# A two-layer decoder kernel: the cross attention's bank uses in another order, a 97-column maximum row, routing weights in two f16 parts, and stream pieces at new places

## The chip, the core and the metric

One core of one Trainium2 chip. TensorE (PE), VectorE (DVE), ScalarE (ACT), GpSimd (POOL) and SyncE (SP, which starts the DMAs) each follow a queue of their own and wait for each other by semaphores. PE reads its operands from SBUF and writes to PSUM, which has eight banks of 512 f32 columns by 128 partitions. The metric is device microseconds for one launch, the median of the runs given.

## The reference

Eight batches of 256 tokens of width 128 go through two post-norm decoder layers; the context of a batch has 1601 keys of 96 channels.

```python
x = _layernorm(x + _L0_attn_ref(x, ...))        # 16 heads of 8, rope, causal
x = _layernorm(x + _L0_xattn_ref(x, ctx_768, ctx_768, ...))   # one head, 1601 keys, no mask
x = _layernorm(x + _L0_ffn_ref(x, ...))         # 32 experts, 8 chosen, one shared
x = _layernorm(x + _L1_attn_ref(x, ...))        # 16 heads of 8, relative positions, causal
x = _layernorm(x + _L1_xattn_ref(x, ctx_768, mask_BxS2_bk0, ...))  # 12 heads of 64, 1601 keys
x = _layernorm(x + _L1_ffn_ref(x, ...))         # 8 small experts
...
# _L0_ffn_ref: the routing
scores = jax.nn.sigmoid(h @ gate_w.T)
sc = scores + gate_bias
group_scores = jax.lax.top_k(sc.reshape(-1, G, E // G), 2)[0].sum(-1)
gidx = jax.lax.top_k(group_scores, TKG)[1]      # 4 of 8 groups; the others are set to 0
tki = jax.lax.top_k(masked, TOPK)[1]
tkw = jnp.take_along_axis(scores, tki, axis=1)
tkw = tkw / (tkw.sum(-1, keepdims=True) + 1e-20) * SCALE
combine = (jax.nn.one_hot(tki, E, dtype=tkw.dtype) * tkw[..., None]).sum(1)
g = jax.nn.silu(jnp.einsum('th,eih->tei', h, w_gate))
u = jnp.einsum('th,eih->tei', h, w_up)
routed = jnp.einsum('tei,ehi->th', g * u * combine[:, :, None], w_down)
...
# _L1_xattn_ref: the cross attention
scores = jnp.einsum('bqhd,bkhd->bhqk', q, k) / jnp.sqrt(jnp.float32(DH))
scores = jnp.where(key_padding_mask[:, None, None, :], -jnp.inf, scores)
out = jnp.einsum('bhqk,bkhd->bqhd', jax.nn.softmax(scores, axis=-1), v).reshape(b, tq, INNER)
return out @ Wo.T + bo
```

## The kernel before, in words

A batch passes through five **fronts**, one after the other: the first self attention (called SA0 here, 33 pieces), the one-head context attention (23), the experts (35), the second self attention (SA1, 33), and the last small-experts layer (`last_ffn`, 10 pieces, run two batches later). The cross attention of layer 1 is the longest part. It is not run as a front: it is the **stream**, 12 heads of 7 key pairs with two pieces for each pair, 168 pieces. While the fronts of batch b run, the stream of batch b−1 runs between them: first the last three heads of batch b−2 (heads 9 to 11, `CUT` = 9), then the first nine heads of batch b−1. The point where these meet, at the end of head 9's fifth pair, is called the **join** here: the tokens of the next batch are transposed (L664), copied by ACT (L1188, L1189), their low parts made by DVE (`tokens_low`, L1856), and from then on the next batch's heads can be projected.

On every engine one function, `run`, writes the program. It takes the pieces of a front in turn, and ahead of each piece it puts as many stream pieces as a hand-written table says. The same table serves PE, DVE, ACT and POOL, so each engine meets the pieces in the same order:

```python
for n in ahead[k]:
    for _ in range(n):
        next(stream)
    next(front)
```

`AHEAD[0]` is batch 0, where the stream places are filled by 32 pieces that fold weights; `AHEAD[1]` is batch 1; `AHEAD[2]` is the loop over batches 2 to 7 (two batches in a turn of the loop); `AHEAD[3]` is what the last `last_ffn` runs beside. Then the last three heads of batch 7 run alone. There is no other scheduler: every engine works strictly in the order written.

One head h of the stream:

- `project` (L896 to L898): three products give the folded query of the head, 99 rows, in bank 4; ACT (`query`, L1290) and DVE (`query_low`, L1833) take it out in two f16 parts, `xq_h` and `xq_l`.
- six `part_max` (L903, one 512-column product each, in bank 0 or 4 by `PART_BANK`) and the rest (L909), each reduced by DVE (L1811, L1817) to `xmax_x`; `highest` (L1827) makes their negated maximum `xneg_x` in f16.
- `max_row` (L917) turns `xneg_x` into a row by two products with one stationary column each; ACT (`row`, L1284) copies the row to partition 96 of `xq_h`, where the score product adds it.
- for each of seven key pairs p: `scores` (L936 to L938, bank 1 or 2), ACT's exponential (L1298), POOL's low part `xp_l` (L1451), and `values` (L954 to L956, bank 3). A pair's first piece holds its scores, its second the values of the pair two places before.
- at the end of a head ACT takes the sums out (L1308), PE turns them (`turn`, L964), ACT copies (`xo_x`, L1316), PE applies the head's output matrix (`output_and_rest`, L976, bank 0), DVE adds to the residual (L1839, L1842).

The **routing** of the experts: PE makes the logits (L1091), ACT the sigmoid, then DVE works through a chain of small operations (L1943 to L2014: group scores, ranks by comparisons, MAX8 and MATCH_REPLACE8) and writes `comb`, the 32 weights of each token. PE transposes it (L1130). DVE splits the transposed weights in three bf16 parts, stacked on 96 partitions (`comb3`, seven operations L2019 to L2030). PE then spreads them: 16 times two products with a 0/1 matrix `sel3b` (L1110), which ACT copies out (L1423). Between the first up-projection and L1130 lie five of the front's piece borders, where the table may put stream pieces.

In SA1, DVE reduces the score products of eight head pairs to row maxima (`smax`, L1733), works on the near positions and writes `nms` (L1755), for which PE waits at L758.

## Time and profile before

| | us |
|---|---|
| median of 3 runs | 1982.89 |
| lowest, highest | 1979.07, 1995.48 |
| the profiled execution | 1990.81 |
| its span | 1988.8 |
| PE busy in it | 1791.2 |
| DVE, ACT, POOL busy | 1186.0, 903.1, 1007.1 |
| granted PE clock, mean (1 is full speed) | 0.906 |

The profiled execution is one run with the profiler on; its span is the time from the first to the last instruction, and 2.0 us lie around it. "Busy" counts the time in which an engine had an instruction in work. The granted clock is a share of the full 2.4 GHz; a value of 0.5 over a stretch means that PE ran at 1.2 GHz in it, and a value between means that it did so in part of it.

### The profile page before, as it was taken

Reading aid. Unit: us, or ns where it says so; the run is one execution under the profiler, and the core shown is the slowest. Engines: PE = TensorE matmul, PEld = TensorE weight load, DVE = VectorE, ACT = ScalarE, POOL = GpSimd, SP = SyncE. Lnnn points to the kernel's source line nnn. Section 1 sums busy time; section 2 is a strip of 40 time slices with the busy share of each in tenths; the row PEclk is TensorE's granted clock in tenths of the full one; section 3 lists DMA queues with packets and bytes.
Section 4 is the critical chain, followed back from the end, with each engine's and each line's share of the span. In section 5 each row is a group of like instructions: output and inputs, shape, how many; then the busy total and the mean of one; then the engine's idle time right before and its main releaser. Section 6 shows DMA issues by size and latency. Waiting matters only on the chain.

```text
span 1988.8 us, 50289 instructions
## 1 busy us (share of the span) xinstructions
PE 1791.2 (90%) x19768; PEld 1373.8 (69%) x19768; DVE 1186.0 (60%) x3121; ACT 903.1 (45%) x1883; POOL 1007.1 (51%) x1088
## 2 busy tenths in 40 slices
PE   5687889899999999999999999989999998999996
PEld 3444477577786777677776777867776777767875
DVE  5354457655675557755676556755577556765553
ACT  2522354345544454345444455434543454444443
POOL 2402363548545664356634584355643576355664
PEclk6675699889998999999998999999999999989998
DMA  6100000001000010000100010000100000000000
GB/s 188 28 1 1 4 26 1 1 2 30 4 2 1 2 29 4 1 4 5 29 2 1 2 29 4 2 3 2 29 4 2 2 2 4 2 1 2 2 2 6
DMA packets 24141, 23.26 MB, mean 12 GB/s; under 512 B 16266, under 2 KB 22132, under 8 KB 23412
## 3 DMA queue, kind: packets, MB, share of 16 engines
q1 hardware_dynamic: 23892, 19.89, 3.8%
q8 instruction: 163, 2.67, 0.5%
q14 instruction: 86, 0.70, 0.1%
HBM read 18.83 MB, written 1.05 MB: 10 GB/s over the span
## 4 chain that ended last, share of the span: by engine, by line
PE 61%; DVE 15%; issue 12%; POOL 7%; ACT 5%; SPq 0%; DVEq 0%; POOLq 0%; DMA 0%; ACTq 0%
PE ps L936 5%; PE ps L938 5%; PE ps L937 5%; PE ps L903 4%; PE ps L954 4%; POOL xp_l L1451 4%; PE ps L955 4%; PE ps L956 3%; PE ps L1115 3%; DVE xmax_x L1811 2%; POOL pr_l L1451 2%; DVE smax L1733 2%; PE ps L976 2%; PE ps L744 2%; PE ps L774 1%
## 5 line engine op out<-in xcount | busy, mean ns | idle before, releaser
L1451 POOL TENSOR_TENSOR xp_l<-xp 128x512 f16<-128x512 f32 (+1 forms) x672 | 659.8, 985 | 723.4 <-ACT xp L1298 722.1
L1298 ACT ACTIVATE xp<-ps 128x512 f32<-128x512 f32 (+1 forms) x672 | 379.8, 565 | 522.4 <-PE ps L938 449.1
L1811 DVE TENSOR_REDUCE xmax_x<-ps 128x1 f32<-128x512 f32 x576 | 391.9, 686 | 271.4 <-PE ps L903 263.2
L1451 POOL TENSOR_TENSOR pr_l<-pr 128x512 f16<-128x512 f32 (+1 forms) x248 | 250.7, 1033 | 108.0 <-ACT pr L1250 104.1
L954 PE MATMUL ps<-cx_tok,xp 128*128 128x97 f16 (+1 forms) x1248 | 196.5, 211 | 1.3 <-ACT oq L1308 0.7
L954 PE MATMUL ps<-c_tok,xp 128*128 128x97 f16 (+1 forms) x1248 | 197.1, 211 | 0.4
L955 PE MATMUL ps<-c_tok,xp 128*128 128x97 f16 (+1 forms) x1248 | 196.5, 211 | 0.0
L956 PE MATMUL ps<-c_tok,xp_l 128*128 128x97 f16 (+1 forms) x1248 | 196.5, 210 | 0.0
L955 PE MATMUL ps<-cx_tok,xp 128*128 128x97 f16 (+1 forms) x1248 | 195.9, 210 | 0.0
L956 PE MATMUL ps<-cx_tok,xp_l 128*128 128x97 f16 (+1 forms) x1248 | 195.7, 210 | 0.0
L936 PE MATMUL ps<-xq_h,c_hl 99*128 99x256 f16 (+1 forms) x624 | 177.1, 284 | 1.4 <-ACT xq_h L1284 1.4
L938 PE MATMUL ps<-xq_h,c_hl 96*128 96x256 f16 (+1 forms) x624 | 177.5, 284 | 0.0
L937 PE MATMUL ps<-xq_l,c_hl 99*128 99x256 f16 (+1 forms) x624 | 176.3, 283 | 0.0
L938 PE MATMUL ps<-xq_h,cx_hl 96*128 96x256 f16 (+1 forms) x624 | 174.7, 280 | 0.0
L936 PE MATMUL ps<-xq_h,cx_hl 99*128 99x256 f16 (+1 forms) x624 | 174.5, 280 | 0.0
L937 PE MATMUL ps<-xq_l,cx_hl 99*128 99x256 f16 (+1 forms) x624 | 173.4, 278 | 0.0
L1733 DVE TENSOR_REDUCE smax<-ps 128x2 f32<-128x512 f32 (+1 forms) x192 | 123.7, 686 | 54.3 <-PE ps L744 52.4
L1250 ACT ACTIVATE pr<-ps 128x512 f32<-128x512 f32 x192 | 104.2, 595 | 77.8 <-PE ps L781 77.6
L903 PE MATMUL ps<-c_hl,xq_h 99*128 99x512 f16 x288 | 116.5, 407 | 22.0 <-DVE xmax_x L1811 12.0
L954 PEld LDWEIGHTS ps<-cx_tok,xp 128*128 128x128 bf16 (+1 forms) x1248 | 124.3, 100 | 10.7 <-issue 5.8
L954 PEld LDWEIGHTS ps<-c_tok,xp 128*128 128x128 bf16 (+1 forms) x1248 | 124.7, 100 | 10.1 <-issue 4.6
L903 PE MATMUL ps<-cx_hl,xq_h 99*128 99x512 f16 x288 | 114.0, 396 | 18.1 <-DVE xmax_x L1811 9.7
(365 smaller groups left out, 4452.6 us busy)
## 6 DMA issues: line engine op xcount, KB each, us to landing
ct<-in_ctxT SPq DMA_DIRECT2D x8, 600.4 KB
raw_tok<-in_ctx SPq DMA_DIRECT2D x8, 576.0 KB
c_wg<-in_wg SPq DMA_DIRECT2D x1, 1088.0 KB, 7.3
c_wu<-in_wu SPq DMA_DIRECT2D x1, 1088.0 KB, 9.5
c_wd<-in_wd SPq DMA_DIRECT2D x1, 1088.0 KB, 4.9
xin<-in_x SPq DMA_DIRECT2D x8, 128.0 KB, 2.1
out<-ys SPq DMA_DIRECT2D x8, 128.0 KB, 1.9
c_wd<-in_sel SPq DMA_DIRECT2D x1, 768.0 KB
```

Of the source, the lines that this page charges most:

```text
L903: mm(bank(PART_BANK[q], P, 0, n), xq_h[:, h, t * P:(t + 1) * P], contexts[b.odd].h[:, k0:k0 + n], start=True, stop=True).then_inc(xa_x[1]. ...
L936: mm(o, c.h[:, cols], xq_h[:, h, :], start=(j == 0), stop=False, skip_group_check=True)
L937: mm(o, c.h[:, cols], xq_l[:, h, :], start=False, stop=False, skip_group_check=True)
L938: m = mm(o, c.l[:, cols], xq_h[0:DC, h, :], start=False, stop=True, skip_group_check=True)
L954: mm(o, xp_high(n, k_, q0, P), c.tok_h[0:k_, kt, :], start=ends[0] and j == 0 and t == 0, stop=False, skip_group_check=True)
L955: mm(o, xp_high(n, k_, q0, P), c.tok_l[0:k_, kt, :], start=False, stop=False, skip_group_check=True)
L956: m = mm(o, xp_l[0:k_, n % 3, q0:q0 + P], c.tok_h[0:k_, kt, :], start=False, stop=ends[1] and j == 1, skip_group_check=True)
L1250: fn(pr[:, g % RING, :], bank(6 + g % 2), ACT.Exp, scale=SA_SCALE).then_inc(sa_e[i].sem, 1)
L1298: fn(xp_slot(i, n)[0:k_, 0:w], bank(first_bank + n % 2, k_, 0, w), ACT.Exp, scale=scale).then_inc(xa_e[i].sem, 1)
L1451: sub = lambda out, a, b_: nc.gpsimd.tensor_tensor(out, a, b_, ALU.subtract)
L1733: red(smax[:, t, heads[0]:heads[-1] + 1:LANES], tiles(bank((6, 7, 5)[g % 3]), (t + 1) * P), AX.X, ALU.max).then_inc(sa_xd[i].sem, 1)
L1811: red(cross.xmax[:, t, c:c + 1], bank(PART_BANK[q], P, 0, PARTS[c][1]), AX.X, ALU.max).then_inc(xa_xd[1].sem, 1)
```

## The change

1. **Stream.** `PART_BANK` goes from `[4, 0, 0, 4, 0, 4]` to `[0, 4, 0, 4, 0, 4]`. `STREAM_PARTS` is replaced by two tables, for parts at the first and at the second piece of a pair; six parts a head as before. `project` and `max_row` go from the first piece of pair 6 to the second piece of pair 5. `output_and_rest` goes ahead of the values in the second piece of pair 4. At the join the transposes, ACT's copies and DVE's `tokens_low` go from the second piece of pair 4, or the first of pair 5, to the first piece of pair 4; PE waits for `xl_ready` at `project` in the second piece of pair 5 and no longer at the part in the first.
2. **Maximum row.** `xneg` gets 97 columns for each 128 queries, all zero but column 96. The two products of a `max_row` have 97 stationary columns in place of one, and the row comes out on partition 96. Two zero fills come into DVE's setup.
3. **Routing weights.** Two f16 parts on 64 partitions in place of three bf16 parts on 96. The weights are scaled up by 1024 on the way and down in ACT's copy. ACT writes the high part from PSUM, one DVE subtraction writes the low part. In the routing chain one comparison and one product become one instruction.
4. **Tables.** All of `AHEAD` is new. In the loop the pieces ahead of SA0, context, `last_ffn`, experts and SA1 were 41, 25, 13, 52 and 37; they are 41, 27, 12, 46 and 40, and two come after the last front piece. Context attention in batch 0 gets three waits on things loaded and made long before.

```diff
-STREAM_PARTS = [[(1, 2)], [(1, 3)], [(1, 4)], [(1, 5)], [], [(2, 0)], [(2, 1)]]
-PART_BANK = [4, 0, 0, 4, 0, 4]
+PARTS_FIRST = {0: (1, 1), 1: (1, 2), 3: (1, 5), 6: (2, 0)}
+PARTS_SECOND = {1: (1, 3), 2: (1, 4)}
+PART_BANK = [0, 4, 0, 4, 0, 4]
...
-                self.xneg = sb("xneg" + c, [P, QT], F16)
+                self.xneg = sb("xneg" + c, [P, QT, DC + 1], F16)
...
-             2: [2, 1, 0, 3, 3, 0, 2, 3, 3, 0, 0, 1, 5, 2, 0, 2, 0, 2, 2, 2, 3, 0, 2, 1, 1, 0, 4, 1, 2, 1, 0, 0, 2, 0, 2],
+             2: [0, 3, 0, 0, 0, 3, 1, 3, 2, 1, 1, 2, 2, 0, 3, 0, 1, 0, 2, 0, 1, 2, 0, 2, 1, 0, 2, 0, 3, 2, 3, 2, 1, 2, 1],
...
-                    m = mm(bank(4, 1, SEQ + t * P, P), cross.xneg[:, t:t + 1], ident16[:], start=opens and t == 0, stop=True, skip_group_check=True)
+                    m = mm(bank(4, DC + 1, SEQ + t * P, P), cross.xneg[:, t, :], ident16[:], start=opens and t == 0, stop=True, skip_group_check=True)
...
-                elif q == 3:
                     bn, hn = b.next_head(h + 1)
-                    if bn is None:
-                        pe.wait_ge(xa_mc[1].sem, xa_mc[1].at(b, h))
-                    else:
+                    if bn is not None:
                         pe.wait_ge(xa_ql[1].sem, xa_ql[1].at(bn, hn + 1))
-                elif q:
-                    pe.wait_ge(xa_xd[1].sem, xa_xd[1].at(b, 7 * h + (2, 3, 4)[(2, 4, 5).index(q)]))
+                else:
+                    pe.wait_ge(xa_xd[1].sem, xa_xd[1].at(b, 7 * h + q - 1))
                 part_max(b, h, q)
...
+                        side_part(b, h, PARTS_FIRST, p)
+                        if joins and p == 4:
+                            pe.wait_ge(xa_xd[1].sem, xa_xd[1].at(b, 7 * (h + 1) + 6))
+                            transposes(b.plus(1), 4)
                         scores(b, h, p)
...
                         yield
-                        if joins and p == 4:
-                            pe.wait_ge(xa_xd[1].sem, xa_xd[1].at(b, 7 * (h + 1) + 6))
-                            transposes(b.plus(1), 4)
+                        side_part(b, h, PARTS_SECOND, p)
+                        bn, hn = b.next_head(h + 1)
+                        if p == 4:
+                            prev = (b, h - 1) if h > 0 else (b.plus(-1), XH - 1) if not b.known(0) else (b, None)
+                            if prev[1] is not None or bn is not None:
+                                output_and_rest(*prev, bn, hn)
+                        if p == 5 and bn is not None:
+                            pe.wait_ge(xa_xd[1].sem, xa_xd[1].at(bn, 7 * hn + 6))
+                            b3, h3 = b.next_head(h + 3)
+                            if b3 is not None:
+                                if joins:
+                                    pe.wait_ge(xl_ready.sem, xl_ready.at(b.plus(1), 1))
+                                project(b3, h3)
+                            max_row(bn, hn, b3 is None)
                         if n >= 2:
                             values(b, *divmod(n - 2, NPAIR))
...
+                act.wait_ge(me_ct.sem, me_ct.at(b, 1))
+                nc.scalar.copy(comb2[0:NE, :], bank(7, NE, 0, SEQ)).then_inc(me_ch.sem, 1)
...
-                step(ts(g1[:, 5, :, :], g1[:, 4, :, :], 4.0, None, ALU.is_lt))
-                settle()
-                yield
-                step(tt(msk[:].rearrange("p t (g c) -> p (t g) c", c=NE // NG), sc[:].rearrange("p t (g c) -> p (t g) c", c=NE // NG),
-                        over(gg[:, 5, :], NE // NG), ALU.mult))
+                yield
+                step(stt(msk[:].rearrange("p t (g c) -> p (t g) c", c=NE // NG), over(gg[:, 4, :], NE // NG), 4.0,
+                         sc[:].rearrange("p t (g c) -> p (t g) c", c=NE // NG), ALU.is_lt, ALU.mult))
...
-                dve.wait_ge(me_ct.sem, me_ct.at(b, 1))
-
-                step(v.tensor_copy(combt[:], bank(7, NE, 0, SEQ)))
-                settle()
-                step(v.tensor_copy(comb3[0:NE, :], combt[:]))
-                settle()
-                step(tt(combt[:], combt[:], comb3[0:NE, :], ALU.subtract))
-                settle()
-                step(v.tensor_copy(combm[:], combt[:]))
-                settle()
-                v.tensor_copy(comb3[NE:2 * NE, :], combm[:])
-                step(tt(combt[:], combt[:], combm[:], ALU.subtract))
-                settle()
-                v.tensor_copy(comb3[2 * NE:, :], combt[:]).then_inc(me_c3.sem, 1)
+                dve.wait_ge(me_ch.sem, me_ch.at(b, 1))
+                tt(comb2[NE:, :], bank(7, NE, 0, SEQ), comb2[0:NE, :], ALU.subtract).then_inc(me_c3.sem, 1)
```

What the tables and the moved lines make of the order is shown at three places of the loop's first batch. The words in brackets are the semaphores that an instruction waits for.

The join on DVE, before. `smax` are SA0's row maxima, L1817 to L1842 the stream's rest, maximum and head sum, L1851 the residual, and L1856 is `tokens_low`.

```order
L1733 TENSOR_REDUCE smax<-ps 128x4 [waits sa_x0]
L1817 TENSOR_REDUCE xmax_x<-ps 128x2 [waits xa_x1]
L1827 TENSOR_REDUCE xneg_x<-xmax_x 128x2 [waits xa_mr1]
L1839 RECIPROCAL xr_x<-ps 128x2 [waits xa_f1]
L1842 SCALAR_TENSOR_TENSOR res_x<-ps,xr_x,res_x 128x128 [waits dve_step]
L1842 SCALAR_TENSOR_TENSOR res_x<-ps,xr_x,res_x 128x128
L1851 TENSOR_TENSOR res_x<-xsx,c_x1bo 128x256 [waits xs_ready5,xs_ready4]
L1856 TENSOR_TENSOR xq_in<-ps,xq_in 128x256 [waits xt_ready4]
```

The same stretch after the change, where L1871 is `tokens_low`:

```order
L1740 TENSOR_REDUCE smax<-ps 128x4 [waits sa_x0]
L1871 TENSOR_TENSOR xq_in<-ps,xq_in 128x256 [waits xt_ready4]
L1740 TENSOR_REDUCE smax<-ps 128x2 [waits sa_x0]
L1832 TENSOR_REDUCE xmax_x<-ps 128x2 [waits xa_x1]
L1842 TENSOR_REDUCE xneg_x<-xmax_x 128x2 [waits xa_mr1]
L1854 RECIPROCAL xr_x<-ps 128x2 [waits xa_f1]
L1857 SCALAR_TENSOR_TENSOR res_x<-ps,xr_x,res_x 128x128 [waits dve_step]
L1866 TENSOR_TENSOR res_x<-xsx,c_x1bo 128x256 [waits xs_ready5,xs_ready4]
```

`tokens_low` has moved ahead of the rest, the maximum, the head sum and the residual, and two more row maxima of SA0 now stand behind it.

The end of the routing on DVE, before: L2014 finishes `comb`, L1811 is a stream part, L2019 to L2030 are the three bf16 parts, L2034 begins the experts' own work.

```order
L2014 TENSOR_SCALAR comb<-comb,wsum 128x32
L1811 TENSOR_REDUCE xmax_x<-ps 128x1 [waits xa_x1]
L2019 COPY combt<-ps 32x256 [waits me_ct]
L2021 CAST comb<-combt 32x256 [waits dve_step]
L2023 TENSOR_TENSOR combt<-combt,comb 32x256 [waits dve_step]
L2025 CAST combm<-combt 32x256 [waits dve_step]
L2027 COPY comb<-combm 32x256 [waits dve_step]
L2028 TENSOR_TENSOR combt<-combt,combm 32x256
L2030 CAST comb<-combt 32x256 [waits dve_step]
L2034 SCALAR_TENSOR_TENSOR gu<-qk,ps 128x256 [waits me_tn]
```

After:

```order
L2024 TENSOR_SCALAR comb<-comb,wsum 128x32 [waits dve_step]
L2024 TENSOR_SCALAR comb<-comb,wsum 128x32
L1818 TENSOR_REDUCE xmax_x<-ps 128x1 [waits xa_x1]
L2028 TENSOR_TENSOR comb<-ps,comb 32x256 [waits me_ch]
L2032 SCALAR_TENSOR_TENSOR gu<-qk,ps 128x256 [waits me_tn]
```

Seven operations have become one, which waits for ACT's copy (`me_ch`); two stream parts, of which one is shown, now stand ahead of it in place of one.

The middle of the routing on DVE, from the last rank comparison to the sum of the chosen weights, before:

```order
L1973 TENSOR_TENSOR gr<-gr,c_before 128x64
L1811 TENSOR_REDUCE xmax_x<-ps 128x1 [waits xa_x1]
L1833 SCALAR_TENSOR_TENSOR xq_l<-ps,a_c,xq_h 99x256 [waits xa_qh1]
L1811 TENSOR_REDUCE xmax_x<-ps 128x1 [waits xa_x1]
L1977 TENSOR_TENSOR gr<-gr 128x128
...
L1811 TENSOR_REDUCE xmax_x<-ps 128x1 [waits xa_x1]
L1984 TENSOR_TENSOR msk<-sc,g 128x64
...
L2003 TENSOR_TENSOR comb<-rep,sg 128x64 [waits dve_step]
L1811 TENSOR_REDUCE xmax_x<-ps 128x1 [waits xa_x1]
L2006 TENSOR_REDUCE wsum<-comb 128x2
```

After:

```order
L1985 TENSOR_TENSOR gr<-gr,c_before 128x64
L1989 TENSOR_TENSOR gr<-gr 128x128 [waits dve_step]
...
L1994 SCALAR_TENSOR_TENSOR msk<-g,sc 128x64 [waits dve_step]
...
L2002 MAX v<-msk 128x8 x2
L1818 TENSOR_REDUCE xmax_x<-ps 128x1 [waits xa_x1]
...
L2013 TENSOR_TENSOR comb<-rep,sg 128x64 [waits dve_step]
L1818 TENSOR_REDUCE xmax_x<-ps 128x1 [waits xa_x1]
L2016 TENSOR_REDUCE wsum<-comb 128x2
```

Of four stream parts and one `query_low` inside the routing two parts are left. On PE the stream pieces between the first up-projection and the transposes of `comb` go from eleven to seven.

## Rows read from the trace of the kernel before

**Rows 1.** Stretches of the span: busy time (instructions) by engine, PE clock, DMA share.

```profile
647.00:878.00 231.00, 213.43 (x2458) 167.12 (x2457) 144.85 (x380) 110.67 (x236) 124.98 (x136) 0.95 0.03 9
1798.00:1958.00 160.00, 153.68 (x1914) 128.50 (x1912) 84.35 (x204) 75.86 (x163) 97.91 (x104) 0.99 0.01 3
```

**Rows 2.** PE's waits, whole span: total us, times, longest us.

```profile
PE ps L903 <- DVE xmax_x L1811: 21.7, 14, 2.4
PE ps L758 <- DVE nms L1755: 20.6, 8, 3.7
PE ps L737 <- DVE smax L1733: 15.8, 32, 0.6
PE ps L903 <- DVE xq_in L1856: 14.2, 7, 2.1
PE ps L1110 <- DVE comb L2030: 12.7, 8, 2.0
PE ps L1130 <- DVE comb L2014: 5.9, 8, 4.8
```

**Rows 3.** The timeline around one join: start, duration, instruction, idle time before.

```profile
659.30 0.39 ACT L1189 ACTIVATE xq_in<-ps 128x256 f16<-128x256 f32 x1
...
661.60 0.41 DVE L1856 TENSOR_TENSOR xq_in<-ps,xq_in 128x256 f16<-128x256 f32 x1
662.07 0.39 PE L903 MATMUL ps<-cx_hl,xq_h 99*128 99x512 f16 x1 [1.97 <-DVE xq_in L1856]
```

**Rows 4.** The stretch behind that join, columns as in rows 1.

```profile
662.00:672.00 10.00, 9.93 (x73) 5.73 (x74) 6.12 (x11) 2.62 (x5) 2.08 (x2) 0.66 0.01 2
```

**Rows 5.** SA1's row maxima and what follows, as stretches.

```profile
599.00:605.50 6.50, 5.12 (x50) 2.81 (x49) 5.94 (x13) 1.06 (x2) 1.04 (x1) 1.00 0.00 0
605.50:616.00 10.50, 8.24 (x67) 4.94 (x66) 8.24 (x15) 1.52 (x3) 2.08 (x2) 0.67 0.01 2
616.00:623.00 7.00, 6.65 (x46) 4.46 (x47) 4.18 (x13) 2.58 (x6) 2.25 (x3) 0.53 0.00 0
```

**Rows 6.** The routing of one batch on DVE, first and last operation.

```profile
522.62 0.42 DVE L1943 TENSOR_TENSOR qk_l<-ps,qk_h 128x256 f16<-128x256 f32 x1 [0.70 <-ACT qk_h L1410]
...
533.17 0.68 DVE L1811 TENSOR_REDUCE xmax_x<-ps 128x1 f32<-128x512 f32 x1
...
536.52 1.05 DVE L2030 CAST comb<-combt 32x256 bf16<-32x256 f32 x1
```

**Rows 7.** The same stretch on PE, behind the transposes of `comb`.

```profile
533.54 0.21 PE L954 MATMUL ps<-cx_tok,xp 128*128 128x97 f16 x1
...
534.07 0.67 PE L976 MATMUL ps<-g_mat,xo_x 97*128 97x129 f32 x4
...
534.64 0.38 PE L903 MATMUL ps<-cx_hl,xq_h 99*128 99x512 f16 x1
534.86 0.27 PE L936 MATMUL ps<-xq_h,cx_hl 99*128 99x256 f16 x1
...
535.52 0.21 PE L954 MATMUL ps<-cx_tok,xp 65*128 65x97 f16 x1
...
537.63 0.61 PE L1110 MATMUL ps<-comb,sel3b 96*128 96x256 bf16 x4 [1.69 <-DVE comb L2030]
```

**Rows 8.** PE's waits in 1798 to 1958, the last heads alone.

```profile
PE ps L896 <- DVE xmax_x L1811: 2.0, 10, 0.2
PE ps L903 <- DVE res_x L1842: 2.0, 11, 0.3
```

**Rows 9.** Weight loads in 1880 to 1960: busy us, mean ns, idle before.

```profile
L898 PEld LDWEIGHTS ps<-xq_in,am_h 128*99 128x99 f16 x6 | 0.8, 126 | 0.0
...
L917 PEld LDWEIGHTS ps<-ident,xneg_x 128*1 128x1 f16 x16 | 0.7, 81 | 1.7 <-issue 1.1 <-DVE xmax_x L1811 0.5
```

**Rows 10.** DVE's groups by line and shape: busy us, mean ns, idle before.

```profile
L1671 DVE TENSOR_SCALAR nr_x<-mv_x 128x2 f32<-128x2 f32 x8 | 18.8, 2344 | 0.3
...
L1671 DVE TENSOR_SCALAR nr_f<-mv_f 128x2 f32<-128x2 f32 x40 | 8.2, 204 | 1.4
```

More of the change, by code:

```diff
@@ L832, in context_attention @@
                 c = contexts[b.odd]
+                if b.known(0):
+                    pe.wait_ge(loaded, 16 * len(loads))
+                    pe.wait_ge(made, SETUP)
+                    pe.wait_ge(unfolded, 2)
                 transposes(b, 1)
@@ L850, in context_attention @@
                 for t in range(QT):
-                    m = mm(bank(5, 1, t * P, P), front.xneg[:, t:t + 1], ident16[:], start=(t == 0), stop=True, skip_group_check=True)
+                    m = mm(bank(5, DC + 1, t * P, P), front.xneg[:, t, :], ident16[:], start=(t == 0), stop=True, skip_group_check=True)
                 m.then_inc(xa_mr[0].sem, 1)
@@ L982, in stream_part @@
             def stream_part(b, h, q):
[L984 to L988 removed]
+                if q == 0:
                     if h >= 3:
@@ L1027, in cross_start @@
                 yield
-                pe.wait_ge(xa_mc[1].sem, xa_mc[1].at(b, 1))
-                for q in range(2):
-                    stream_part(b, 1, q)
+                stream_part(b, 1, 0)
                 yield
@@ L1377, in cross_steps @@
                             turned(b.plus(-1), XH - 1, NPAIR * h + p)
-                        if h == CUT and p == 4 and not b.known(NB - 1):
-                            stream(b.plus(1), 4)
                         yield
@@ L1422, in experts @@
                         act.wait_ge(me_cb.sem, me_cb.at(b, k + 1))
-                        fn(spread(k), bank(7 - 2 * (k % 2)), ACT.Copy, scale=1.0 / UP ** 2).then_inc(me_cc.sem, 1)
+                        fn(spread(k), bank(7 - 2 * (k % 2)), ACT.Copy, scale=1.0 / (UP ** 2 * SHARE_UP)).then_inc(me_cc.sem, 1)
                         if k % 2:
@@ L1563, in _ @@
             v.memset(nms[:], 0.0).then_inc(dve_self, 1)
+            for side in (front, cross):
+                v.memset(side.xneg[:], 0.0).then_inc(dve_self, 1)
             v.memset(spread_h[:], 0.0).then_inc(dve_self, 1)
@@ L1811, in reduce_part, with side_part @@
                 red(cross.xmax[:, t, c:c + 1], bank(PART_BANK[q], P, 0, PARTS[c][1]), AX.X, ALU.max).then_inc(xa_xd[1].sem, 1)
+            def side_part(b, h, where, p):
+                if p in where:
+                    ahead, q = where[p]
+                    bn, hn = b.next_head(h + ahead)
+                    if bn is not None:
+                        reduce_part(bn, hn, q)
             def reduce_rest(b, h):
@@ L1897, in cross_start @@
                 yield
-                for q in range(2):
-                    reduce_part(b, 1, q)
+                reduce_part(b, 1, 0)
                 yield
@@ L1906, in cross_steps @@
                     for p in range(NPAIR):
-                        if h == CUT and p == 5 and not b.known(NB - 1):
+                        side_part(b, h, PARTS_FIRST, p)
+                        if h == CUT and p == 4 and not b.known(NB - 1):
                             tokens_low(b.plus(1))
-                        for ahead, q in STREAM_PARTS[p]:
-                            bn, hn = b.next_head(h + ahead)
-                            if bn is not None:
-                                reduce_part(bn, hn, q)
                         yield
+                        side_part(b, h, PARTS_SECOND, p)
                         bn, hn = b.next_head(h + 1)
@@ L1927, in cross_steps @@
                         bn, hn = b.next_head(h + 3)
-                        if p == 6 and bn is not None:
+                        if p == 5 and bn is not None:
                             query_low(bn, 1, hn)
```

71 lines of the change are left out of this document (29 added, 42 removed), and 26 rows, old and new, of the table AHEAD.

## The prediction

> **What bounds the kernel now.** I read the stretches first [rows 1]. In one loop batch, 231 us, PE is busy for 213.4 us while DVE, the next, is at 144.9: PE sets the time. Two things are to be won there. One is PE's idle time, 231.0 − 213.4 = 17.6 us a batch. The other is the clock: 0.95 on average, so at most (1 − 0.95) × 231 = 11.6 us are lost by running part of the time at 1.2 GHz. With the stream alone, 1798 to 1958, the clock is 0.99 and PE busy for 153.7 of 160 us: what the stream alone loses is small, and the losses come where fronts and stream meet. The second view is the list of PE's waits [rows 2]; it names DVE nearly everywhere. Divided by the batches: 21.7 us for the stream's part maxima, of which the longest, 2.4 us, comes back in every loop batch; 2.6 us for `nms`; 0.5 us for each `smax`; 2.0 us at each of seven joins; 1.6 us for the three-part shares. Last I looked at stretches around the long waits for their clock: 0.66 in the 10 us behind a join [rows 4], 0.67 and 0.53 in the 17.5 us around SA1's row maxima and `nms` [rows 5].
>
> **The join.** Before, `tokens_low` runs at 661.60 behind the rest, the maximum, the head sum and the residual, and the part that waits for it begins 0.47 us later, after 1.97 us of idling [rows 3]. ACT's second copy had ended at 659.30 + 0.39 = 659.69, so DVE's queue alone costs 1.9 us. After the change `tokens_low` stands before that work, and PE's first user is `project` in the second piece of pair 5. Between the new transposes and that user PE has the scores of pairs 4 and 5, one values block and an output with its rest. From one stretch [rows 7]: a part takes 534.86 − 534.64 = 0.22 us, scores 535.52 − 534.86 = 0.66, a values block 534.07 − 533.54 = 0.53, an output with its rest 534.64 − 534.07 = 0.57. That makes 0.66 + 0.66 + 0.53 + 0.57 = 2.4 us without any front piece. The chain needs the two copies, about 0.8 us at 0.39 each, about 0.4 before the first of them, the low parts and their 0.47, and one reduction of 0.68 that DVE may be in: 2.35 us at most. So I take the wait as gone: −2.0 × 7 = −14 us. The moved copies put about 0.8 us ahead of one exponential on ACT, which is busy for 110.7 of 231 us, and what waits behind `tokens_low` on DVE are two of SA0's row maxima; I cost both at nothing, and at 0.5 us a batch (one `smax` wait) if DVE meets the copies early.
>
> The clock behind a join gives (1 − 0.66) × 10 = 3.4 us. With the wait gone PE has no gap there that the rows show, so I take this back too: −3.4 × 7 = −24, with an end at nothing.
>
> **The shares.** Seven DVE operations, from behind the reduction at 533.17 to the end of L2030 at 537.57, some 3.8 us, become one subtraction of the kind that takes 0.41 us and an ACT copy of about 0.4. PE waited 1.69 us of them at 537.63 [rows 7] and 12.7 us in all [rows 2]. What L1110 waits for is now 0.4 + 0.4 and up to two stream reductions on DVE, 1.4 us, over about 2 us of PE work (the values, the output, the part and the scores of [rows 7] are 535.52 − 533.54 = 2.0): −13. Down to 64 partitions L1110 streams the same columns: nothing.
>
> **The routing ahead of the shares.** Here the new table works against the kernel. DVE's chain ran from 522.62 to 533.17 [rows 6], 10.55 us, with four stream reductions and one `query_low`, about 3.1 us, inside: its own work is about 7.4 us. It now loses an operation (0.25) and holds two reductions (1.3): about 8.5 us. PE has seven stream pieces in place of eleven: four values blocks, three scores and four parts, 4 × 0.53 + 3 × 0.66 + 4 × 0.22 = 4.9 us. The eleven, with five values, six scores, five parts, a projection, a maximum row and a turn, were about 8.4; PE waited about 0.9 there ((21.7 − 7 × 2.4 + 5.9 − 4.8) / 7, [rows 2]), which leaves 1.2 for the up-projection and the like. So PE has 6.1 us of work and waits some 2.4 us, where it waited 0.9: **+1.5 a batch, +12 us** over eight, between nothing (front pieces under way) and +3 a batch.
>
> **SA1.** The table puts nine stream pieces in place of four between the row maxima and five in place of three before `nms`. Two more pieces cover 0.66 + 0.53 = 1.2 us of the 2.6: −1.1 × 6 = −7. Of the two slow stretches, (1 − 0.67) × 10.5 = 3.5 us and (1 − 0.53) × 7 = 3.3, I take one as gone, since the first of them has PE busy for only 8.24 of 10.5 us and that is where five pieces go: −3.4 × 6 = −20, between nothing and −40.
>
> **Borders that lose their cover.** SA0's second piece and its late ones (1, 2, 1 before; 0, 1, 0 now) have less or nothing ahead of them: three places at one `smax` wait each, 0.5 us, +1.5. SA1's second, its `near` and its second score pair: +1.7. The up and down loop of the experts goes from 24 stream pieces to 17, over waits of some 0.5: +1.2. Together +4.4 × 6 = **+26 us**, from +5 (the other engines are early) to +40.
>
> **The stream itself.** Alone, `project` and `part` wait about 0.2 us each a head, 4.0 us in all [rows 8]: the query bank is now freed by a part reduced two pairs earlier and the rest comes one values block earlier, so −4. `max_row` has PE's scores, values and `project` ahead of it, at least 1.5 us, over a reduction and a maximum on DVE; ACT's `row` stays ahead of `query`. The **97-column row**: the two products stream 128 columns as before, and only the weight load can differ, 126 ns for a 99-column one against 81 for one column [rows 9]. 192 loads by 0 to 45 ns are 0 to 8.6 us; loads overlap with products, so I take +3. The added zero fills, two in the setup, and the waits in batch 0, for things long there, I cost at nothing, since DVE's fills run while weights are still on the way, and at 1 us otherwise.
>
> **What stays.** The 2.4 us wait for a part maximum comes back each batch from `nr_x`, a small DVE operation that takes 2344 ns on average where the same shape takes 204 as `nr_f` [rows 10]. The stream piece that holds it stands at the same place of the context front before and after, so I leave it: nothing, or −2.4 × 7 = −17 if POOL is out of step with it.
>
> The Trainium skill, in "SBUF — State Buffer", section "Who interferes with whom", says why such an operation can be long: a copy, cast or tensor_scalar on DVE in its two-port form shares a port pair with GpSimd, and whoever comes second is blocked entirely. The row of `nr_x` fits that, and so does the 1.05 us of the cast L2030. By that rule the new subtraction, with one input from PSUM and one from SBUF, cannot be blocked, and the sum for the shares has no upper tail from it.
>
> **The sum**, against the profiled execution of 1990.8: −14 − 24 − 13 + 12 − 7 − 20 + 26 − 4 + 3 = −41, so 1950. That execution lies 0.4% above the median, 1982.9; 2.06% off the median gives **1942 us**. Without the two clock terms the sum is +3: the waits that go and those that come are about equal, and the forecast is in truth that the clock comes back.
>
> **The rivals.**
> *No change.* The slow stretches move instead of vanishing: the routing's 2.4 us wait and the uncovered borders bring the slow clock behind them as the join's wait did. Then −24 and −20 fall away: 1983 + 3 = 1986. For it speaks that waits are moved, not removed; against it that at the join both a wait and its cause go. To it belongs that the join's change doesn't do what it says, because the copies or the transposes come late themselves: +5.4 × 7 = 38 on the forecast, 1980.
> *Slower.* One more step of the same price: besides the stretches of now, the routing and SA0's bare borders each get one of 3.4 us in every batch. From the 1986 of the last case that is 6.8 × 6 = +41, so 2027. It decides from one such stretch a batch: 1986 + 20 = 2006 is slower by over 1%. The place would be the routing and the stretch behind it, where PE now has 6.1 us of work for 8.5. Against it speaks that before the change waits of about 1 us in the routing did not put a long slow stretch there.
> *More.* Both of SA1's slow stretches go (−20), and the bare borders cost only +5 (−21): 1942 − 41 = 1901; with the blocked `nr_x` out of step 17 less.
>
> **How the numbers follow.** A measurement of this kernel tells about 1%, 20 us, from no change. The forecast, 1915 to 1963, gets 0.52; more than that 0.13; no change 0.21; slower 0.14. So faster 0.65. The range leaves about 0.1 at either end: 1897 to 1998, which takes in the bounds of the routing (+12, +24 against +12), the borders and SA1.
>
> **What the profile after would show.** Right: no wait of `project` for `xq_in` above 0.3 us at the joins, clock near 1 behind them; PE's wait for the shares gone, its wait for `comb` at 2 to 2.5 us in each batch; the wait for `nms` nearer 1.5; a loop batch of about 226 us. Wrong: stages whose clock stays at 0.95 with their slow stretches behind the routing; `smax`, `near` and `xt_f` waits that add up to more than 5 us a batch; a wait at L917 in every head. What would upset it most is the clock, since 44 of the 82 us that I forecast as gains hang on where it falls, and the rows show only where it fell before.

## The result and the profile after

The median fell from 1986.72 us (four runs of before, 1979.07 to 1995.48) to **1884.08 us** (four runs, 1883.22 to 1893.43): ratio 0.9486, interval 0.9442 to 0.9531. That is 5.1% less, where 2.1% was forecast, and below the range. The profiled execution took 1884.16 us, its span is 1882.4.

The stretches of the changed kernel, columns as in [rows 1]: a loop batch, the last heads alone, and a long stretch for the clock.

```profile
617.00:835.00 218.00, 202.25 (x2458) 163.12 (x2458) 141.05 (x372) 111.19 (x234) 124.53 (x136) 0.99 0.03 9
1700.00:1855.00 155.00, 153.86 (x2014) 135.82 (x2012) 87.66 (x210) 81.35 (x171) 102.69 (x109) 1.00 0.01 3
250.00:1850.00 1600.00, 1499.75 (x18167) 1218.10 (x18167) 1021.72 (x2677) 814.73 (x1719) 914.92 (x993) 0.99 0.03 8
```

The long stretch of before:

```profile
250.00:1850.00 1600.00, 1485.48 (x16940) 1163.11 (x16941) 999.02 (x2604) 759.07 (x1611) 859.29 (x929) 0.94 0.03 7
```

A loop batch takes 218 us in place of 231 [rows 1]. PE is busy about as long in the 1600 us, but with 18167 products in place of 16940: it works faster, not more often. The clock explains most of that, 0.99 in place of 0.94: (1 − 0.94) × 1600 = 96 us lost before, 16 now.

PE's waits after, the list that answers to [rows 2]:

```profile
PE ps L908 <- DVE xmax_x L1818: 29.2, 28, 1.8
...
PE ps L775 <- ACT pr L1253: 9.7, 19, 0.7
PE ps L738 <- DVE smax L1740: 9.0, 19, 1.0
PE ps L1103 <- DVE qk_l L1955: 8.0, 6, 1.3
...
PE ps L680 <- ACT xt_f L1194: 7.5, 8, 3.5
...
PE ps L1118 <- DVE h L2041: 6.2, 11, 0.6
PE ps L1133 <- DVE comb L2024: 5.5, 4, 2.5
PE ps L775 <- DVE slots L1773: 5.4, 14, 0.5
...
PE ps L683 <- ACT xt_f L1194: 4.9, 8, 0.7
...
PE ps L759 <- DVE nms L1762: 3.7, 2, 2.5
```

The waits for `xq_in` and for the shares are gone; the wait for `nms` is 3.7 us in place of 20.6, none of it in the loop batches; new are many short ones. All in all PE idles 1882.4 − 1700.5 = 181.9 us, where it was 1988.8 − 1791.2 = 197.6. So the waits brought 16 us of the 106; the other 90.7 are PE's busy time, 1791.2 − 1700.5.

The join after, which answers to [rows 3]:

```profile
628.41 0.44 PE L665 MATMUL ps<-c_ident,xsx 128*128 128x128 f32 x2
...
629.15 0.39 ACT L1192 ACTIVATE xq_in<-ps 128x256 f16<-128x256 f32 x1
629.71 0.41 DVE L1871 TENSOR_TENSOR xq_in<-ps,xq_in 128x256 f16<-128x256 f32 x1
...
632.42 0.31 PE L901 MATMUL ps<-xq_in,am_h 128*99 128x256 f16 x1
```

`tokens_low` ends at 630.12, and `project` (L901) comes 2.3 us later without waiting for it.

### The profile page after: what moved, and what is told of

It reads as the page before. It is cut to its first block, busy times and chain, and to the rows that moved or that the text cites. A ratio compares the mean times of both kernels' runs of the same rounds, so it can differ in the third digit from the quotient of the medians.

```text
span 1882.4 us, 50260 instructions
## 1 busy us (share of the span) xinstructions
PE 1700.5 (90%) x19768; PEld 1343.9 (71%) x19768; DVE 1158.8 (62%) x3067; ACT 913.1 (49%) x1891; POOL 1003.5 (53%) x1088
## 4 chain that ended last, share of the span: by engine, by line
PE 72%; DVE 13%; ACT 7%; issue 5%; POOL 3%; SPq 0%; DVEq 0%; DMA 0%; ACTq 0%; POOLq 0%
PE ps L941 6%; PE ps L943 6%; PE ps L908 6%; PE ps L942 6%; PE ps L959 5%; PE ps L960 5%; PE ps L961 5%; PE ps L1118 3%; PE ps L981 2%; DVE smax L1740 2%; DVE xmax_x L1818 2%; POOL pr_l L1456 2%; PE ps L782 2%; PE ps L775 1%; PE ps L745 1%
## 5 line engine op out<-in xcount | busy, mean ns | idle before, releaser
L1818 DVE TENSOR_REDUCE xmax_x<-ps 128x1 f32<-128x512 f32 x576 | 387.0, 685 | 184.6 <-PE ps L908 178.6
L959 PE MATMUL ps<-cx_tok,xp 128*128 128x97 f16 (+1 forms) x1248 | 192.0, 208 | 0.6 <-POOL xp_l L1456 0.6
L959 PE MATMUL ps<-c_tok,xp 128*128 128x97 f16 (+1 forms) x1248 | 192.3, 209 | 0.0
L961 PE MATMUL ps<-c_tok,xp_l 128*128 128x97 f16 (+1 forms) x1248 | 191.7, 207 | 0.0
L960 PE MATMUL ps<-c_tok,xp 128*128 128x97 f16 (+1 forms) x1248 | 191.5, 208 | 0.0
L960 PE MATMUL ps<-cx_tok,xp 128*128 128x97 f16 (+1 forms) x1248 | 191.2, 208 | 0.0
L961 PE MATMUL ps<-cx_tok,xp_l 128*128 128x97 f16 (+1 forms) x1248 | 191.2, 207 | 0.0
L943 PE MATMUL ps<-xq_h,c_hl 96*128 96x256 f16 (+1 forms) x624 | 172.2, 276 | 0.0
L941 PE MATMUL ps<-xq_h,c_hl 99*128 99x256 f16 (+1 forms) x624 | 172.0, 276 | 0.0
L942 PE MATMUL ps<-xq_l,c_hl 99*128 99x256 f16 (+1 forms) x624 | 170.8, 274 | 0.0
L960 PEld LDWEIGHTS ps<-cx_tok,xp 128*128 128x128 bf16 (+1 forms) x1248 | 122.9, 98 | 14.0 <-issue 0.9
L959 PEld LDWEIGHTS ps<-cx_tok,xp 128*128 128x128 bf16 (+1 forms) x1248 | 122.2, 98 | 6.8 <-issue 2.5
```

What stands on the lines that cost most here:

```text
L941: mm(o, c.h[:, cols], xq_h[:, h, :], start=(j == 0), stop=False, skip_group_check=True)
L942: mm(o, c.h[:, cols], xq_l[:, h, :], start=False, stop=False, skip_group_check=True)
L943: m = mm(o, c.l[:, cols], xq_h[0:DC, h, :], start=False, stop=True, skip_group_check=True)
L959: mm(o, xp_high(n, k_, q0, P), c.tok_h[0:k_, kt, :], start=ends[0] and j == 0 and t == 0, stop=False, skip_group_check=True)
L960: mm(o, xp_high(n, k_, q0, P), c.tok_l[0:k_, kt, :], start=False, stop=False, skip_group_check=True)
L961: m = mm(o, xp_l[0:k_, n % 3, q0:q0 + P], c.tok_h[0:k_, kt, :], start=False, stop=ends[1] and j == 1, skip_group_check=True)
```

## The experiments

Ratios are against runs of the kernel before on the same chip, with a 95% interval in brackets; the changed kernel's is 0.9486. Differences of two ratios are given in us of about 1990. "The clock" of a run is the granted clock of 250 to 1850 us.

**Tables alone** (e1), the new `AHEAD` in the kernel before. 

> The kernel before with the new tables alone (and the three waits of batch 0): stream pieces keep their old inner order, the shares stay in three parts. Theory A, the placement of stream pieces decides where the slow clock falls: most of the gain is here, 1890 to 1920 us, and the PE clock of loop batches is 0.97 or more. Theory B, the stream's own reordering (join, bank order, where project stands) gives the gain and the tables were only fitted to it: 1960 to 2000 us, clock near 0.95, the wait for xq_in still about 2 us a join. My forecast's sum without clock, routing +12, SA1 -7 and borders +26 against the shares not changed, would give about 2000.

Ratio 1.0026 (1.0002 to 1.0051). Theory A as it stood falls: no gain. The clock did rise, 0.94 to 0.96, but PE idled 1987.0 − 1764.3 = 222.7 us, 25 more than before.

**All but the tables** (e2), the changed kernel with the old `AHEAD`. 

> The changed kernel with the tables of before. Theory A: a small gain, the join (-14), the shares (-13) and the heads alone (-4), some 1950 us, clock at most 0.96. Theory B: 1885 to 1910, clock 0.97 or more in the loop batches. If neither alone gives much (both above 1950), the two need each other.

Ratio 0.9800 (0.9775 to 0.9824), 1943 us, clock 0.96. Theory B falls too: the stream's reordering without the tables gives 40 us of the 102. The time is near the 1950 that theory A had for this run, but theory A had put the rest of the gain on the tables alone, which e1 refutes.

**Shares alone** (e3): the lines of part 3 of the diff in the kernel before. 

> Of the change only the routing weights in two f16 parts and the fused comparison. My sum's term: -13 us, so 1970, the wait for comb at the shares gone. If the slow stretches that follow the shares in some batches go too (3.4 us long at half clock, or 6.8, three or four of them): up to 10 us more, 1960. If the wait only moves to the next user: 1980.

Ratio 0.9913 (0.9882 to 0.9945), 17 us. The wait for the shares is gone, but PE idles only 7 us less in all (1962.7 − 1772.5 = 190.2); the clock is 0.96 for 0.94.

**Row alone** (e4): the lines of part 2. 

> Of the change only the 97-column maximum row. My term: +3 us, between 0 and +8.6 (192 loads of 97 columns by up to 45 ns more than one column): 1983 to 1992. A loss over 10 us would say that the loads lie on the path; a gain would say that the one-column form cost something that its rows do not show.

Ratio 0.9878 (0.9837 to 0.9919): a gain of 24 us where I had a small loss. The timeline on PE around one maximum row in the kernel before, with one column:

```profile
263.36 0.27 PE L898 MATMUL ps<-xq_in,am_h 128*99 128x256 f16 x1
263.56 0.27 PE L917 MATMUL ps<-ident,xneg_x 128*1 128x128 f16 x2
263.77 0.28 PE L936 MATMUL ps<-xq_h,c_hl 99*128 99x256 f16 x1
```

The same place with 97 columns:

```profile
262.90 0.27 PE L898 MATMUL ps<-xq_in,am_h 128*99 128x256 f16 x1
263.00 0.28 PE L917 MATMUL ps<-ident,xneg_x 128*97 128x128 f16 x2
263.12 0.27 PE L936 MATMUL ps<-xq_h,c_hl 99*128 99x256 f16 x1
```

Read the starts, not the durations: a product of 256 columns follows the one before it 0.11 us later, as L936 to L938 do. With one column the row begins 0.20 us after the product before it, and the scores begin 0.21 us after the row, whose two products need 0.11. With 97 it is 0.10 and 0.12. One column costs 0.19 us a head, 0.09 to 0.1 on either side. 96 heads and 8 rows of the context attention make 104 × 0.19 = 20 us, an estimate from this one place; the other heads' rows at the full clock have the same starts, and PE idles no less than before in this run (1968.6 − 1766.5 = 202.1 us).

**64 columns** (e12):

```diff
+                self.xneg = sb("xneg" + c, [P, QT, 64], F16)
...
+                    m = mm(bank(4, 64, SEQ + t * P, P), cross.xneg[:, t, :], ident16[:], ...)
```

> The kernel before with 64 stationary columns in place of one in the maximum row; the row comes out on partition 0 as before. If only a very narrow weight costs the 93 ns on either side: start differences of 109 and 112 ns as with 97 columns and 18 us less, 1965 on this chip. If any weight of at most half the array costs them: 202 and 205 as with one column, and no change.

```profile
263.20 0.27 PE L898 MATMUL ps<-xq_in,am_h 128*99 128x256 f16 x1
263.40 0.30 PE L917 MATMUL ps<-ident,xneg_x 128*64 128x128 f16 x2
263.63 0.28 PE L936 MATMUL ps<-xq_h,c_hl 99*128 99x256 f16 x1
```

Sixty-four columns cost as much as one, 0.20 and 0.23. So PE pays on both sides of weights of 1 or of 64 columns between weights of 97 to 128; with 97 it doesn't. The Trainium skill, "TensorEngine Tiling (Array Packing)", section "Key Properties", has the rule: "Changing tiling mode (not just tile) drains the TensorE". The rows would fit it if the narrow weights ran in another mode than the wide ones; the page doesn't say that they do, and no run here shows the mode. The ratio was 0.9921 (0.9886 to 0.9956) all the same, with the clock at 0.96 for 0.94 and the waits of [rows 2] nearly unchanged: some 16 us that no term of mine covers. It is a warning: a gain of this size can come from the clock alone, so the 17 us of e3 and the 24 us of e4 don't by themselves prove their terms. The 20 us of the row rest on the starts.

**Parts undone in the changed kernel**: the row with one column (e6). 

> The changed kernel with the one-column maximum row again. In the trace of before the products around a one-column row start 202 ns after the projection and let the scores start 205 ns later; with 97 columns it was 109 and 112. If that is a price of changing the width of the weights, it comes back in each of 96 heads: 96 x 0.19 = +18 us, 1902. If the gain of the row alone came through the clock instead, it would not return here, where the clock is nearly full: 1884 to 1888.

Ratio 0.9684 (0.9630 to 0.9738), 39 us more: twice the 20, and the clock fell from 0.99 to 0.96.

Three-part shares (e7). 

> The changed kernel with the three bf16 parts and the unfused comparison again. Seven DVE operations of 3.8 us in place of one and a copy: under the new table PE has about as much work there as before, so the wait for comb returns at 1.6 us or a little more, 8 times: +13 to +20. Theory C adds a slow stretch behind it in some batches, up to 3.4 x 8 = 27: 1897 to 1930. Theory D: 1897 to 1904.

Ratio 0.9581 (0.9528 to 0.9633), 19 us more; the wait for the shares is back with 13.2 us in all, the clock is 0.98. PE idles 8 us more (1903.7 − 1713.7 = 190.0). The products that spread the shares show one thing more. In the changed kernel they have 64 rows, here 96. First the changed kernel, then this run:

```profile
515.15 0.21 PE L961 MATMUL ps<-cx_tok,xp_l 128*128 128x97 f16 x1
515.29 0.61 PE L1113 MATMUL ps<-comb,sel 64*128 64x256 f16 x4
515.83 0.28 PE L941 MATMUL ps<-xq_h,cx_hl 99*128 99x256 f16 x1
```

```profile
523.68 0.21 PE L962 MATMUL ps<-cx_tok,xp_l 128*128 128x97 f16 x1
523.73 0.60 PE L1114 MATMUL ps<-comb,sel3b 96*128 96x256 bf16 x4
524.17 0.28 PE L942 MATMUL ps<-xq_h,cx_hl 99*128 99x256 f16 x1
```

Four products with 64 rows begin 0.14 us after the product before them and hold the next one 0.54 us; with 96 rows it is 0.05 and 0.44. That is 0.19 us again, as for the narrow columns. The number type differs too, f16 and bf16, so that the rows are the cause is a reading and not shown. The trace of the changed kernel has 28 such groups in batches 1 to 7, about 5 us in all.

The join at its old pieces (e5). 

> The changed kernel with the join's transposes, copies and low parts back at their old pieces. Theory C, a wait of about 2 us on PE brings a slow-clock stretch behind it: the wait for xq_in is back at up to 2 us a join, and slow stretches of 3.4 to 6.8 us behind it, +14 to +35 us, 1898 to 1919. Theory D, the slow clock follows the kind of work of a stretch and not the gap: +14 at most, no new slow stretches behind the joins. If the new table's SA0 pieces cover the wait: no change, and the join's move was not needed.

Ratio 0.9588 (0.9515 to 0.9662), 20 us more with an interval that nearly reaches none. The list of PE's waits of this run:

```profile
PE ps L901 <- DVE xq_in L1871: 5.1, 7, 0.9
```

Only 0.7 us of waiting comes back at a join, where theory C had 2.0, and the clock in the 10 us behind each of the seven joins stays 1.00. So this run is nearest to the third case, and it can't tell what a wait of 2 us would do here. PE's first user of the tokens is still `project`, a piece later than the part of before, and that seems to cover most of the wait by itself. Where the 20 us come from stays open: in the profiled run PE idles 1.4 us more and is busy 11.9 us more.

**The old stream order under the new tables** (e9): new tables, shares and row in the kernel before. 

> New tables, two-part shares and 97-column row, with the stream's inner order of before (banks, parts, project and join). If the tables need the new stream order: the waits that the tables alone brought (the part that waits for query_low 28 us in all, for the head sum 9, project for a part 10) stay, and the time is the one of the tables alone less the row's 20 to 40 and the shares' 17 to 25: 1925 to 1955. If row and shares were what the tables needed: 1885 to 1905.

Ratio 0.9882 (0.9830 to 0.9935), 1969 us, above both forecasts. So with the same tables, shares and row the stream's order alone is worth 0.9882 − 0.9486, 79 us. PE's waits there:

```profile
PE ps L907 <- DVE xq_l L1841: 27.4, 9, 4.2
PE ps L907 <- DVE xq_in L1864: 14.2, 7, 2.1
```

With the old order a part needs the bank that `query_low` empties, and the new table puts that `query_low` into the routing on DVE, behind most of its chain: 4.1 to 4.2 us in each of the six loop batches. The old order's parts and the new table don't fit each other; with the new order this wait is nearly gone. The idle time is the smaller share of the 79 us: PE idles 1963.8 − 1759.1 = 204.7 us, 23 more than in the changed kernel, and the rest is busy time, with the clock at 0.96 for 0.99.

**One old table in the changed kernel**: SA1's row (e15). 

> The changed kernel with the old table row for SA1 in the loop (37 pieces in place of 40, the three others come after the last front piece). My terms for SA1 were -7 for the wait for nms, -20 for its slow stretch and +10 for its bare borders: the time goes up by 10 to 27 us, 1895 to 1912, and the wait for nms is back at 2.6 us a batch. If the clock there depends on other things: +0 to +7.

Ratio 0.9631 (0.9588 to 0.9673), 29 us more. Two stretches of it:

```profile
728.00:748.50 20.50, 20.19 (x121) 13.90 (x121) 8.02 (x21) 9.00 (x19) 4.76 (x5) 0.50 0.00 1
...
800.00:824.00 24.00, 20.71 (x171) 12.51 (x171) 18.18 (x39) 6.57 (x13) 8.64 (x9) 0.72 0.01 1
```

The time lies just above the forecast range. The slow clock is back in SA1 (0.72), as forecast, with 21.2 us of waits for `nms` in all, 1.9 or 3.9 a loop batch where I had 2.6. But the stretch behind the routing, 728 to 748, whose table was not touched, also ran at 1.2 GHz throughout, with PE busy for 20.19 of 20.5 us. It does so in three of the six loop batches. The profiled execution, 1937.1 us, is the longest of the six, 15.5 above their median, so these stretches need not be in every run. In the changed kernel the routing and what follows it show

```profile
712.00:748.50 36.50, 33.32 (x344) 26.92 (x342) 25.88 (x83) 18.57 (x42) 14.33 (x16) 0.95 0.02 5
```

The experts' row (e16). 

> The changed kernel with the old table row for the experts in the loop (52 pieces in place of 46; the six are taken from the end of SA1 and from what came after it). My terms were +12 for the routing and +7 for the up and down loop: the time falls by up to 19 us, 1866. If the new row is what fits the new stream order: waits of 1 us and more for parts in the routing, +5 to +25 us, 1890 to 1910.

Ratio 0.9516 (0.9472 to 0.9561): 6 us more, inside the measurement; a fall of 19 us is outside it. PE's waits from the first up-projection to the transposes of `comb`, both included, fall from 3.2 or 4.2 us a loop batch to 2.1, so the price of the new row at that place is there. But PE idles 1890.7 − 1707.8 = 182.9 us in all, 1 more than with the new row: what the old row saves in the routing it loses elsewhere.

**More cover for the routing** (e10, e11): in the loop's row for the experts, position 2 from 0 to 2, positions 14 and 18 one less; in e11 also position 4 from 0 to 1 and position 21 one less.

> The changed kernel; in the loop's table for the experts two stream pieces move from the up and down loop to between the logits and the first up-projection, where PE waits 1.33 us for DVE's qk_l in each batch and 1.85 for a part right behind. If PE's cover is what the routing lacks: 1.0 to 1.3 us a batch, 6 to 8 us, 1876 to 1880. If DVE is the bound there (the two parts' reductions delay its chain by as much): 1882 to 1888. What the shifted slow stretches do is not foreseen: up to 7 us either way.

> As the run with two pieces moved, and one more piece from the up and down loop to inside the routing: another 0.5 to 0.9 us of cover a batch: 1870 to 1878; if DVE is the bound: 1882 to 1890.

Ratios 0.9551 (0.9501 to 0.9601) and 0.9579 (0.9530 to 0.9630), 13 and 19 us more. The wait for `qk_l` went, and PE's wait for parts, on one line of e10's list, took more than its place:

```profile
PE ps L908 <- DVE xmax_x L1818: 42.6, 31, 3.3
```

A stream piece brings its own reduction into the queue that PE waits for: DVE is the bound there. Both runs took longer than that case's forecast, and the clock fell to 0.97.

**The filled join** (e8):

```diff
                                 if joins and p == 5:
+                                    for _ in range(16):
+                                        mm(bank(3, P, 256, 256), contexts[b.odd].h[:, 0:P], xq_h[:, h, :], start=False, ...)
                                     pe.wait_ge(xl_ready.sem, xl_ready.at(b.plus(1), 1))
```

> The kernel before with 16 idle-time products (256 columns each, into PSUM columns that nobody reads) ahead of the join's wait, about 1.8 us of work in a wait of 2.0; the end of the wait stays where it was. Theory C: the slow stretches behind the joins go, and with them 1.7 to 3.4 us a join: 12 to 24 us, some 1966 on this chip. Theory D: no change, 1985, and the slow stretches stay.

Ratio 0.9926 (0.9895 to 0.9958), 15 us. Stretches behind the join and behind the next long wait, 50 us on:

```profile
657.00:668.00 11.00, 10.47 (x118) 7.17 (x116) 9.45 (x18) 3.39 (x7) 4.02 (x4) 1.00 0.01 2
...
706.00:720.00 14.00, 11.43 (x114) 8.81 (x114) 8.96 (x20) 5.35 (x11) 10.60 (x14) 0.88 0.35 90
```

Behind the join the clock is 1.00, where it was 0.66 [rows 4], though the part still begins 0.06 us after `tokens_low` ends: there the idle time was the cause. It is so at all seven joins: in the 10 us behind them the clock of before is 0.66 six times and 0.83 once, with the filled wait 1.00 each time. But a new slow stretch came around 713, where the kernel before had none (710 to 724 at 1.00) with the same 2.4 us wait.

**A pause at the start** (e13 of before, e14 of the changed kernel): three zero fills of an unused tile ahead of DVE's other setup.

> The kernel before with three zero fills of an unused tile in DVE's setup, 0.48 us each by the fill of nms of the same shape, so that all work starts 1.4 us later. If the slow stretches come from the order of work: +1.4 us, no more, and the same stretches at the same instructions. If they depend on how the program lies against something outside it: the stretches move and the time changes by up to 15 us either way.

> The changed kernel with the same pause of 1.4 us. Order of work: 1885 to 1887, slow stretches at the same instructions. Something outside: up to 15 us either way, above all to the worse, since there is little slow time left to lose.

Ratios 1.0006 (0.9978 to 1.0033) and 0.9454 (0.9409 to 0.9499). Batch 0 takes the pause up: in e14 PE's first product comes at 11.33 in place of 9.74 us, but batch 1's first projections (L680) at 188.8 in place of 188.6. So these runs hardly test whether the slow stretches come from the order of work or from something outside. They do show that times and clock (0.94 and 0.99 again) come back from run to run. In e14 the slow stretches of 250 to 1850 are also those of the changed kernel, each 0.2 us later, which is what the order of work would do.

**The filled start** (e17, e18):

```diff
+                for _ in pieces:
+                    if b.known(0):
+                        for _ in range(3):
+                            mm(bank(4, P, 256, 256), ident16[:], spread_h[:, 0, 0:256], start=True, ...)
+                    yield
```

> The changed kernel; after each piece of batch 0's first three fronts PE runs three products that nobody reads (256 columns, 0.11 us each at full clock), 273 in all, some 29 us at full clock. About 100 us of the first 150 run at half clock, with PE busy for about three quarters of them. If idle time holds the clock down: the clock there rises above 0.8 and the kernel ends 5 to 25 us earlier, 1860 to 1880. If the waits there are for chains on DVE and ACT that the clock does not shorten, or the fill delays real products: 1884 to 1900.

> The same with six products after each piece, 546 in all, some 58 us at full clock, against about 30 us of waits in those fronts. If idle time holds the clock down: clock near 1 from 20 us on, and the fill's own 20 to 30 us beyond the waits against 30 to 40 us of clock: 1865 to 1890. If not: 1910 to 1940.

Ratios 0.9500 (0.9445 to 0.9555) and 0.9569 (0.9489 to 0.9648), medians 1885.67 and 1891.77 us: no gain. The first fronts in the changed kernel, 10 to 135 us:

```profile
10.00:135.00 125.00, 95.41 (x614) 59.16 (x612) 62.41 (x191) 50.33 (x80) 36.76 (x35) 0.69 0.27 75
```

With three products after each piece:

```profile
10.00:135.00 125.00, 113.68 (x885) 78.68 (x884) 66.16 (x196) 50.87 (x82) 37.64 (x37) 0.88 0.27 75
```

With six:

```profile
10.00:135.00 125.00, 117.86 (x1074) 93.04 (x1073) 60.55 (x177) 48.86 (x77) 36.75 (x35) 0.99 0.28 75
```

The clock follows PE's work, 0.69, 0.88, 0.99. It brings next to nothing: batch 1's first projections begin at 188.6, 185.4 and 195.7 us, and the 3 us of the second don't show in its time. That batch 0 waits for chains on DVE and ACT is the likely reason; no run tests it by itself. No version faster than the changed kernel was found.

## Why the prediction was wrong

The direction and the main cause (the clock) were right; the size was less than half of what came. Three steps failed: the clock was taken from two places alone, the row's width was priced by its weight load alone, and the wait behind `nr_x` was left standing. Term by term:

- **The join**, −14 and −24: right. The wait is gone and the clock behind it holds, (1 − 0.66) × 10 at six joins and half of that at the seventh, 22 us. e8 shows that the idle time was what slowed the clock there. How much of the 38 us is due to the moved copies is less sure: in e5, without that move, the clock behind the joins holds too.
- **The shares**, −13: the wait itself went, 12.7 us. In the runs with and without it PE's idle time differs by only 7 and 8 us, and the rest of the 17 (alone) and 19 (in the changed kernel) is clock or open. The 64 partitions, which I had put at nothing, come with about 5 us by the starts of the products (e7). Padding them to 96 rows was not tried.
- **The routing**, +12: right in size for the loop, with the wait at another place. In each loop batch PE waits 1.8 us for a part there, and in every second one 1.0 us more for `comb`: 2.3 on average, where I had 2.4 at `comb` alone. The 1.3 us wait for `qk_l` ahead of it, 8.0 us in all, I missed.
- **SA1**, −7: right in net, by luck. The wait for `nms` went in the six loop batches (−17), where I had it cut by less than half, and one of 1.6 us for a part came in each (+10), which I had not. −20: somewhat small. Most of both slow stretches went, which I had put among the rivals; a short one is left in every second batch, as these two stretches of the changed kernel show:

```profile
577.00:600.00 23.00, 19.37 (x257) 14.10 (x256) 14.76 (x37) 10.31 (x22) 13.90 (x15) 0.93 0.01 2
793.00:816.00 23.00, 19.14 (x271) 13.57 (x268) 15.26 (x38) 11.38 (x23) 15.01 (x16) 1.00 0.01 1
```

  Over the six loop batches that is 3 × (1 − 0.93) × 23 = 5 us of slow clock. Before, the same 24 us of each batch had 0.72, 0.72, 0.79, 1.00, 0.72 and 0.72, together 32 us. So 27 us came back. e15 puts the new row at 29 us, part of it at a place outside SA1.
- **Bare borders**, +26: nearer 20. L775's waits rose from 2.9 + 1.4 to 9.7 + 5.4 us, those at L680, L683 and L1118 by some more, while `smax` fell from 15.8 to 9.0.
- **Heads alone**, −4: right. In 1700 to 1855 one wait of 0.3 us is left.
- **The 97-column row**, +3: wrong in sign, and the step that failed is "only the weight load can differ". The load is only one price of a weight's width; the other, 0.19 us a row around the load, stood in the timeline of before as starts 0.20 us apart where 0.11 is usual for these products. −20 us in place of +3.
- **What stays**: wrong. `nr_x` still takes 2.96 us in the changed kernel (its median), but no part waits behind it. That is 17 us which I had left standing. In e2, with the old tables, the wait is gone too, but there `nr_x` took only 0.9 us, so the runs don't say whether the order or the table hides it.
- **The clock** was the mis-sized sum. I had 44 us from two places. (0.99 − 0.94) × 1600 = 80 us came between 250 and 1850, give or take 16 by the rounding. The two places gave 22 and 27; the rest came at stretches that I had not priced.

Together: 80 from the clock, 16 from waits, 20 from the row make 116 for 106; part of the slow time had been waiting anyway, as in [rows 5], where PE was busy for 8.24 of 10.5 us. Counted by PE's own time the sum closes. The busy time fell by 90.7 us. The row is 20 of it, and the 64-row products take 5 back, which leaves some 76 for the clock, an estimate, where I had 44. The idle time fell by 16 us; my terms for waits (−14 − 13 + 12 − 7 + 26 − 4) add up to nothing, so the miss there is about the 17 us behind `nr_x`.

The other fault was to add the parts. Tables alone give 0.3% more, all but the tables 2.0% less, both 5.1% less: the new tables pay only with the new stream order. One reason shown is the part's wait for `query_low` in the routing, which the new order takes away (e9). A sum of terms, each read from the kernel before, cannot show that.

What stays open is where the clock falls. Filling idle time took the slow clock away in the cases shown (e8, e17, e18), but the list of waits doesn't say which stretch will be slow: e12 gained 0.8% with the same waits, and e15 brought a slow 20 us to a place that was not touched.

## What to carry to other kernels

Look at the starts of neighbouring products, not only at waits and loads: a stationary operand of 1 or 64 columns between wide ones cost PE time on both sides here, and padding it with zeros to 97 columns was free. An operand cut to 64 rows came with the same price. Where PE runs at two speeds, count the slow time of the whole trace first and take it as a term with wide bounds: here nearly every edit moved it, and no list of waits told where. Where a change has a schedule and a structure fitted to each other, test them apart before adding their terms.

## What the runs showed of the hardware

- Weights of 1 and of 64 columns between weights of 97 to 128 delay the products on both sides by about 0.1 us each; 97 columns don't (before, e12, e4). f16 products with 64 rows between products of 99 and 128 rows were delayed in the same way, 0.19 us a group; bf16 ones with 96 rows weren't (the changed kernel, e7).
- Filling idle time with products that nobody reads raised the granted clock from 0.69 to 0.88 and 0.99 over 125 us (e17, e18), and from 0.66 to 1.00 behind a join (e8).
- A stretch of 20.5 us stayed at 1.2 GHz with PE busy for 20.19 us of it (e15), so being busy did not by itself bring the clock back there.
